# The third layer's attention weights: one operand of 128 rows that holds the whole relative bias

### What is the reference?

```python
q, k, v = split(x @ qkv_w.T + qkv_b)             # 12 heads of 16
rel_h = einsum("bnhwc,hkc->bnhwk", q, Rh)        # 32 per query
rel_w = einsum("bnhwc,wkc->bnhwk", q, Rw)        # 32 per query
bias = (rel_h[..., :, None] + rel_w[..., None, :]).reshape(b, NH, h * w, h * w)
attn = softmax(einsum("bnqd,bnkd->bnqk", q, k) * scale + bias)
out = einsum("bnqk,bnkd->bnqd", attn, v) @ proj_w.T + proj_b
```

### What was edited?

The operand of the third layer's second pass becomes 128 rows: 32 rows of the low part of the column bias, 32 of its high part, 48 of split queries, and 16 that hold the high and low parts of 8 of the 32 row-bias values (8 image rows, two tiles of keys). The column bias is taken relative to column 0, so that its two rows 0 are free and take the maxima. A head has two such operands: `qs` serves tiles 0, 1, 4 and 5, `qy` tiles 2, 3, 6 and 7, and after the first use of each GpSimd's DMA queue writes the next 8 key rows into its last 16 rows. SyncE copies 80 rows of `qs` and 32 of `rl` into `qy`, and the 32 into `qs` once the first pass of the head is done; the maxima go to both operands, after these copies have landed. ScalarE copies the high part of the row bias a second time, into `rl`. The keys are loaded twice, with different one-hot rows. The matmul of `rl` by `hot` is gone, and with it the zeroing of the rest of `rl`. The one-hot and far rows go through device memory, and `rl` has three buffers for four.

```diff
 BR = 6 * HD
+RLB = 3
 THREE = (3, 2, 1)
...
 HEAD_IN = {"A": 16 * 2, "C": 16 * 3, "D": 16 * 2}
-MAX_IN = 16 * MR
+MAX_IN = {"A": 16 * MR, "C": 16 * (2 * MR + 3), "D": 16 * MR}
+KEY_ROWS = 8
+SLOT = POS + PARTS
+HOT = POS + W + 2 * KEY_ROWS
+ORDER_H = KEY_ROWS * (np.arange(H) % (H // KEY_ROWS)) + np.arange(H) // (H // KEY_ROWS)
+ROWS_IN = {"A": 16 * NBUF, "C": 16 * (NBUF + 8), "D": 16 * (NBUF + 8 + 8)}
 STORE_OUT = 16 * 3
...
     tok = np.arange(N)
-    hot = np.concatenate([np.arange(H)[:, None] == tok[None, :] // W,
-                          np.arange(W)[:, None] == tok[None, :] % W]).astype(np.float32)
-    c["onehot"] = hot
+    column = np.arange(W)[:, None] == tok[None, :] % W
+    column_or_max = column | (np.arange(W)[:, None] == 0)
+    key_row = np.arange(KEY_ROWS)[:, None] == tok[None, :] // W % KEY_ROWS
+    c["onehot"] = np.concatenate([ORDER_H[:, None] == tok[None, :] // W, column, column_or_max,
+                                  key_row, key_row]).astype(np.float32)
     start = np.clip(np.arange(H) - WIN // 2, 0, H - WIN)
     seen = (np.arange(H)[:, None] >= start[None, :]) & (np.arange(H)[:, None] < start[None, :] + WIN)
     far = np.where(seen, 0.0, BIG).astype(np.float32)
-    c["far"] = np.concatenate([far[:, tok // W], far[:, tok % W]]).astype(np.float32)
+    c["far"] = np.concatenate([far[ORDER_H][:, tok // W], far[:, tok % W]]).astype(np.float32)
...
             m.dtw = sb(first, "dtw", [R, KD, CP])
-            m.hot_in = sb(first, "hot_in", [POS, N])
+            m.hot_in = sb(first, "hot_in", [HOT, N])
             m.far_in = sb(first, "far_in", [POS, N])
+            m.hot = sb(first, "hot", [HOT, N], F32R)
+            m.far = sb(first, "far_rows", [POS, N], F32R)
             m.spread_in = sb(first, "spread_in", [CP, NG, P])
             m.rel_in = [sb(first, f"rel_in{i}", [BR, H, H]) for i in range(2)]
             m.rel_t = m.spread_in[:, 0:N // P, :].rearrange("p a (b c) -> p (a b) c", c=H)
         with ExitStack() as relative:
-            m.rl = [sb(relative, f"rl{i}", [WIDE, N], F32R) for i in range(NBUF)]
+            m.rl = [sb(relative, f"rl{i}", [WIDE, N], F32R) for i in range(RLB)]
+            m.qy = [sb(relative, f"qy{i}", [P, N], F32R) for i in range(2)]
             m.qb = [sb(relative, f"qb{i}", [BR, N], BF16) for i in range(NBUF)]
...
-    return MAX_IN * NH // 2 * ATTN.index(L)
+    return sum(MAX_IN[K] for K in ATTN[:ATTN.index(L)]) * NH // 2
...
         out = claim(("scores", n))
-        qs, ks = m.qs[h % NBUF], m.ks[h % NBUF]
+        qs, ks = m.qs[h % NBUF], m.ks[h % (2 if L == "C" else NBUF)]
         if i == 0:
...
                 pe.wait_ge(m.pos_zero, 2 * NBUF)
-            if h == 0 and L == "C":
-                pe.wait_ge(m.hot_in_ks, 16 * NBUF)
-            if h == 0 and L == "D":
-                pe.wait_ge(m.far_in_qs, 16 * NBUF)
+            if h == 0 and L in ("C", "D"):
+                pe.wait_ge(m.rows_in, ROWS_IN[L])
         for f in range(2):
...
         h, i = divmod(g, steps)
-        qs, ks = m.qs[h % NBUF], m.ks[h % NBUF]
+        qs, ks, rows = m.qs[h % NBUF], m.ks[h % NBUF], ROWS
         if i == 0:
-            pe.wait_ge(m.h.nm_in[h % 2], maxima_before(L) + MAX_IN * (h // 2 + 1))
+            pe.wait_ge(m.h.nm_in[h % 2], maxima_before(L) + MAX_IN[L] * (h // 2 + 1))
             if h == 0 and L == "A":
-                pe.wait_ge(m.ones_in, 16 * NBUF)
+                pe.wait_ge(m.rows_in, ROWS_IN[L])
+        if L == "C":
+            ks, rows = m.ks[2 + h % 2], P
+            if i // 2 % 2:
+                qs = m.qy[h % 2]
+            if i == 0:
+                pe.wait_ge(s.keys_in[h % 2], 16 * (h // 2 + 1))
+                pe.wait_ge(s.first_slots, 32 * (h + 1))
+            if i in (4, 6):
+                pe.wait_ge(s.next_slots, 16 * (2 * h + i // 2 - 1))
         for f in range(2):
             t, q0, nq = (2 * i + f, *queries[2 * i + f]) if L == "D" else (i, f * HF, HF)
             if g:
                 pe.wait_ge(s.pt, 2 * (g - 1) + f + 1)
             elif f == 0:
                 claim("weights")
-            last = nc.tensor.matmul(m.wps[:, f, 0:nq], ks[0:ROWS, t * P:(t + 1) * P],
-                                    qs[0:ROWS, q0:q0 + nq], start=True, stop=L != "C")
-            if L == "C":
-                if g == 0 and f == 0:
-                    pe.wait_ge(m.rest_zero, NBUF)
-                last = nc.tensor.matmul(m.wps[:, f, 0:nq], m.hot[:, t * P:(t + 1) * P],
-                                        m.rl[h % NBUF][:, q0:q0 + nq], start=False, stop=True)
-            last.then_inc(s.st_ps, 1)
+            nc.tensor.matmul(m.wps[:, f, 0:nq], ks[0:rows, t * P:(t + 1) * P],
+                             qs[0:rows, q0:q0 + nq], start=True, stop=True).then_inc(s.st_ps, 1)
...
         act.wait_ge(s.rq_ps, 2 * h + axis + 1)
+        if axis == 0:
+            nc.scalar.activation(m.rl[h % RLB][0:H, :], m.ring[0:H, slot[("relative", h, axis)], :], ACT.Copy)
         nc.scalar.activation(m.qs[h % NBUF][axis * H:(axis + 1) * H, :].rearrange("p (r c) -> p r c", r=H),
...
         if h >= 2:
-            act.wait_ge(m.h.nm_in[h % 2], maxima_before(L) + MAX_IN * (h // 2))
+            act.wait_ge(m.h.nm_in[h % 2], maxima_before(L) + MAX_IN[L] * (h // 2))
         nc.scalar.activation(m.nm[h % 2][:, 0, :], maxima_of(m, L, h, slot), ACT.Copy,
                              scale=-1.0).then_inc(s.nm_hi, 1)
     def send_maxima(h):
         act.wait_ge(s.nm, h + 1)
+        if L == "C":
+            act.wait_ge(m.h.nm_in[h % 2], rows_landed(h))
         for r in range(MR):
-            dst, src = m.qs[h % NBUF][ROW_M + r:ROW_M + r + 1, :].bitcast(F32), m.nm[h % 2][:, r, :].bitcast(F32)
-            act.dma_start(dst.rearrange("r (t n) -> r t n", t=NT), src).then_inc(m.h.nm_in[h % 2], 16)
+            dst, src = maximum_row(m, L, m.qs[h % NBUF], r), m.nm[h % 2][:, r, :].bitcast(F32)
+            act.dma_start(dst, src).then_inc(m.h.nm_in[h % 2], 16)
...
         dve.wait_ge(s.rq_hi, 2 * h + axis + 1)
-        rows = slice(axis * H, (axis + 1) * H)
-        hi = m.qs[h % NBUF][rows, :].bitcast(F32).rearrange("p (r c) -> p r c", r=H)
-        lo = m.rl[h % NBUF][rows, :].rearrange("p (r c) -> p r c", r=H)
+        hi = m.qs[h % NBUF][axis * H:(axis + 1) * H, :].bitcast(F32).rearrange("p (r c) -> p r c", r=H)
+        lo = m.rl[h % RLB][(axis + 1) * H:(axis + 2) * H, :].rearrange("p (r c) -> p r c", r=H)
         nc.vector.tensor_tensor(lo, by_image(m.ring[0:H, slot[("relative", h, axis)], :], axis), hi,
...
+def rows_landed(h):
+    return maxima_before("C") + MAX_IN["C"] * (h // 2) + 16 * 3
+def maximum_row(m, L, tile, r):
+    row = (H, 0)[r] if L == "C" else ROW_M + r
+    return tile[row:row + 1, :].bitcast(F32).rearrange("r (t n) -> r t n", t=NT)
 def collect(nc, eng, m, L, h):
...
 def attn_pool(nc, pool, m, L):
+    s = m.s[L]
+    steps = STEPS[L]
+    def key_rows(dst, h, f):
+        src = m.rl[h % RLB][f:2 * H:H // KEY_ROWS, :].bitcast(F32)
+        return pool.dma_start(dst[SLOT:P, :].bitcast(F32), src)
+    def first(h):
+        pool.wait_ge(s.rq, 2 * h + 1)
+        if h >= 1:
+            pool.wait_ge(s.first_slots, 32 * h)
+        if h >= 2:
+            pool.wait_ge(s.st_ps, 2 * steps * (h - 1))
+        key_rows(m.qs[h % NBUF], h, 0).then_inc(s.first_slots, 16)
+        key_rows(m.qy[h % 2], h, 1).then_inc(s.first_slots, 16)
+    if L == "C":
+        first(0)
     for h in range(NH):
-        collect(nc, pool, m, L, h)
+        if L == "C":
+            if h + 1 < NH:
+                first(h + 1)
+            pool.wait_ge(s.st_ps, 2 * (steps * h + 2))
+            key_rows(m.qs[h % NBUF], h, 2).then_inc(s.next_slots, 16)
+            if h:
+                collect(nc, pool, m, L, h - 1)
+            pool.wait_ge(s.st_ps, 2 * (steps * h + 4))
+            pool.wait_ge(s.next_slots, 16 * (2 * h + 1))
+            key_rows(m.qy[h % 2], h, 3).then_inc(s.next_slots, 16)
+        else:
+            collect(nc, pool, m, L, h)
+    if L == "C":
+        collect(nc, pool, m, L, NH - 1)
...
         sp.dma_start(q[ROW_Q:ROW_M, :], m.qkd[0, :, rows, :]).then_inc(m.h.heads[u], 16)
-        sp.dma_start(k[ROW_Q:ROW_M, :], m.qkd[1, :, rows, :]).then_inc(m.h.heads[u], 16)
-    def maxima(h):
+        if L != "C":
+            sp.dma_start(k[ROW_Q:ROW_M, :], m.qkd[1, :, rows, :]).then_inc(m.h.heads[u], 16)
+        elif h < 2:
+            keys(h, m.ks[h]).then_inc(m.h.heads[u], 16)
+    def keys(h, tile):
+        return sp.dma_start(tile[ROW_Q:ROW_M, :].bitcast(F32), m.qkd[1, :, h * HD:(h + 1) * HD, :])
+    def other_operand(h):
+        sp.wait_ge(s.rq, 2 * h + 2)
+        if h >= 2:
+            sp.wait_ge(s.st_ps, 2 * steps * (h - 1))
+        keys(h, m.ks[2 + h % 2]).then_inc(s.keys_in[h % 2], 16)
+        sp.dma_start(m.qy[h % 2][H:SLOT, :].bitcast(F32),
+                     m.qs[h % NBUF][H:SLOT, :].bitcast(F32)).then_inc(m.h.nm_in[h % 2], 16)
+        sp.dma_start(m.qy[h % 2][0:H, :].bitcast(F32),
```

(88 more changed lines are left out.)

### Where does the old version spend its time?

One profiled execution on the slowest core, in us unless ns is written; L12 is line 12 of the kernel. 1 busy time (PEld: TensorE's weight loads), 2 busy tenths in 40 slices (PEclk: granted clock), 3 DMA queues, 4 the chain that ended last, 5 costly groups with the idle time before them and its releaser, 6 DMA issues.

```text
span 980.0 us, 12074 instructions; the slowest of 8 cores (971.6 to 980.0 us)
## 1 busy us (share of the span) xinstructions
PE 834.2 (85%) x4686; PEld 430.0 (44%) x4686; DVE 608.9 (62%) x579; ACT 422.6 (43%) x718; POOL 226.6 (23%) x197
## 2 busy tenths in 40 slices
PE   6779999999956576784788589999999999778898
PEld 2445555544323222222213356666666643433443
DVE  3776777732748898899965386666666604344542
ACT  1316776762235343343212315555546550235551
POOL 3000009300006476584621000111211111002231
PEclk8959999999985788796899759999999999969989
DMA  4361222000015455454541450101100002431201
GB/s 101 118 190 33 71 76 67 24 7 7 0 51 125 124 124 140 120 123 125 131 74 40 161 187 25 32 29 47 38 29 29 5 8 45 146 128 59 63 25 38
DMA packets 29160, 72.60 MB, mean 74 GB/s; under 512 B 7632, under 2 KB 10744, under 8 KB 29104
## 3 DMA queue, kind: packets, MB, share of 16 engines
q1 hardware_dynamic: 25008, 68.53, 25.3%
q0 software_dynamic: 3456, 1.68, 0.8%
q10 hardware_dynamic: 640, 1.62, 0.5%
HBM read 48.00 MB, written 18.87 MB: 68 GB/s over the span
## 4 chain that ended last, share of the span: by engine, by line
PE 32%; DMA 9%; DVE 5%; ACT 2%; issue 1%; POOL 1%; SPq 1%; ACTq 0%; DVEq 0%; POOLq 0%
PE ring L818 7%; PE ring L788 5%; PE px L848 5%; PE ring L823 4%; DMA oc<-os 3%; PE ring L765 3%; DMA ks<-qk_split 3%; PE px L857 2%; PE ring L732 1%; DVE mx L1126 1%; PE px L1394 1%; DMA dts<-dt_rows 1%; PE ring L675 1%; PE ring L725 1%; POOL dn L1231 1%
## 5 line engine op out<-in xcount | busy, mean ns | idle before, releaser
L1126 DVE TENSOR_REDUCE mx<-ring 128x1 f32<-128x1024 f32 (+1 forms) x240 | 265.5, 1139 | 134.9 <-PE ring L788 134.5
L991 ACT ACTIVATE pt<-ring 128x512 f32<-128x512 f32 (+1 forms) x480 | 249.8, 571 | 153.4 <-PE ring L818 86.2
L818 PE MATMUL ring<-qs,ks 114*128 114x512 f32 (+1 forms) x480 | 186.1, 433 | 13.1 <-DMA qs<-nm 7.0
L788 PE MATMUL ring<-ks,qs 112*128 112x512 f32 (+1 forms) x480 | 153.7, 436 | 24.5 <-issue 12.5
L1707 POOL TENSOR_TENSOR hc<-hs,crep 128x1024 f32<-128x1024 f32 x47 | 114.5, 2440 | 195.1 <-DVE hs L1655 188.8
L1380 PE MATMUL ring<-duh,spread 96*128 96x512 f32 x192 | 79.2, 548 | 74.0 <-DVE hs L1655 68.0
L788 PEld LDWEIGHTS ring<-ks,qs 112*128 112x128 f32 x480 | 93.9, 212 | 79.5 <-issue 37.3
L1655 DVE TENSOR_TENSOR_SCAN hs<-dts,ring 128x1024 f32<-128x1024 f32 x48 | 109.7, 2286 | 28.9 <-ACT dts L1536 26.7
L818 PEld LDWEIGHTS ring<-qs,ks 114*128 114x128 f32 x480 | 87.8, 194 | 88.5 <-ACT pt L991 61.9
L848 PE MATMUL px<-pt,vo 128*32 128x256 f32 x1536 | 103.6, 387 | 0.0
L1380 PEld LDWEIGHTS ring<-duh,spread 96*128 96x128 f32 x192 | 43.2, 244 | 133.7 <-DVE hs L1655 102.2
(11 more groups left out here) (179 smaller groups left out, 779.0 us busy)
## 6 DMA issues: line engine op xcount, KB each, us to landing
dts<-dt_rows SPq DMA_DIRECT2D x48, 512.0 KB
qk_split<-hi SPq DMA_DIRECT2D x24, 384.0 KB, 4.8
qs<-qk_split SPq DMA_DIRECT2D x36, 192.0 KB
ks<-qk_split SPq DMA_DIRECT2D x36, 192.0 KB
qk_split<-lo SPq DMA_DIRECT2D x12, 384.0 KB, 9.7
qb<-q_parts SPq DMA_DIRECT2D x12, 192.0 KB
dt_rows<-xn ACTq DMA_DIRECT2D x4, 384.0 KB, 3.0
q_parts<-part SPq DMA_DIRECT2D x2, 576.0 KB, 5.7
```

The costliest lines, as they stand in the source:

```text
L788: last = nc.tensor.matmul(out[:, f * HF:f * HF + nk], qs[0:ROW_M, t * P:(t + 1) * P], ks[0:ROW_M, k0:k0 + nk], start=True, stop=True)
L818: last = nc.tensor.matmul(m.wps[:, f, 0:nq], ks[0:ROWS, t * P:(t + 1) * P], qs[0:ROWS, q0:q0 + nq], start=True, stop=L != "C")
L991: nc.scalar.activation(m.pt[g % PTB][:, f * nq:(f + 1) * nq], m.wps[:, f, 0:nq], ACT.Exp, scale=1.0 if L == "C" else HD ** -0.5).then_inc( ...
L1126: nc.vector.tensor_reduce(out, ps, AX.X, ALU.max).then_inc(s.mx_used, 1)
```

### How fast was the old version?

| | |
|---|---|
| median of 3 runs | 980.72 us |
| profiled execution, its own time | 981.83 us |
| span of its slowest core (core 2) | 980.0 us (others from 971.6) |
| busy, of the span | PE 85%, DVE 62%, ACT 43%, POOL 23% |
| second pass of the third layer | 587 to about 807 us |
| in it, `rl` by `hot` | 192 matmuls, each some 0.4 us from start to modelled end |
| granted clock, 600 to 720 us | 1.00 |
| granted clock, 540 to 600 us | 0.70 and 0.67 |
| in 30 us of it (630 to 660) | PE 30.0 us, DVE 19.3, ACT 17.6, POOL 5.0 |

### What happened to the run time?

Slower: a run takes 3.1% more time than it did.

The changed kernel takes 1020.02 us (median of 4 runs, 1011.64 to 1039.16) where the kernel before takes 980.29 in the same session. The ratio to before is 1.031, 95% interval 1.028 to 1.035: 30 us slower, where 24 us faster was forecast.

A forecast was written before the change was run, and what follows sets the result against it. The prediction took TensorE to bound the kernel around the change. From 980.7 us it took 25 for the heads and 5 for the last pairs and added 7 for the rewrites: about 957 us, range 944 to 973.

The forecast's parts named there:

- 30 saved and 7 given back: Third layer's second pass: 25 us over 12 heads plus 5 from the last pairs saved; 7 us lost to 24 rewrites.
- The saving of a plain pair: Third layer: two steps without the `rl` by `hot` matmuls fall from 4.09 to 3.17 us, about 0.9 us less.
- The saving per head: Third layer: about 7 of 8 steps save 0.45 us each, minus 1.0 us: 2.1 us a head, 25 over 12.
- longer ScalarE chain: Around the relative scores: one more ScalarE copy of 32x1024 adds about 1.0 us; weight matmuls saved beside it bring nothing.
- The rewrites: Key rows of steps 4 and 6: landing 2.1 us after issue, plus 0.6 to issue; 24 at 0.3 us, 7 us.
- The forecast's own way to slower: Each of 24 rewrites 2.5 us late, 60 us standstill against 30 gained, about 1011 us; slower by over 1% given 0.07.
- The maxima: Third layer: they wait for two landings but are wanted only some 9 us after being ready, so should arrive in time.

### Why was the prediction wrong?

The main cause of the measured outcome is that the change put transfers onto the path that TensorE waits for, while the matmuls it took away no longer set the pace once they were gone. In the third layer's second pass, with the transfers that rewrite key rows within a head left out, the pass takes 212.6 us; as changed, with them, 229.7; before the change, 219.7. So the rewrites cost 17 us there and the rest of the change brings 7, where the forecast had 30 saved and 7 given back. Of the 17, 12.6 go when nobody waits for the rewrites, and 4.5 more when they are not sent. Another 17 us were lost outside the pass, where the forecast had nothing: 9.5 ahead of it, 5.4 at its end, 2.2 in the fourth layer.

- **The saving of a plain pair was right.** It was forecast that two steps take about 0.9 us less, since the first layer runs the same matmuls in 3.17 us for 4.09. Without the rewrites, the two pairs of a head that are away from the relative scores take 3.18 and 3.41 us for 4.09 and 4.11, means over the cores and the eight heads with relative scores from the second on.
- **The saving per head was not.** The forecast gave seven of eight steps 0.45 us each and charged 1.0 us for the added ScalarE copy, 2.1 us a head. Without the rewrites these eight heads together take 154.4 us for 155.0, so they save nothing; 6.5 of the 7.1 us come from the last three heads, which have no relative scores beside them. What the two plain pairs save is lost in the other two: the pair with the relative scores takes 8.14 us for 6.87, and the one behind it 4.57 for 4.31. Three causes show. TensorE waits 1.24 us for VectorE ahead of the second axis; VectorE returns ring slots late after a subtraction of 1.22 us and three maxima in 3.49; and the relative scores wait for the coming head's keys, 2.5 us a core in all and up to 1.7 at once, as these keys now have two buffers for four. The last is a cost that the forecast had at nothing. The longer ScalarE chain was real (4.22 us for 3.37 from the first to the second axis), but taking the added copy away shortened the pass by only 3.5 us, because the wait for keys then grew to 9.5 us a core.
- **The rewrites were priced at 0.3 us each, 7 us in all; TensorE waited 25.4 us for them in the mean of the cores (19.9 to 29.7).** This is the term that was missed most plainly. The landing was taken as 2.1 us, from a 4 KB transfer. The same 64 KB take a median of 2.2 us where SyncE moves nothing beside them. The first rewrite of a head, for step 4, takes a median of 5.1 us (3.7 to 6.3) beside SyncE's copy of 128 KB and key load of 192 KB, which on core 0 are issued within 2 us behind it; 3.8 us were to be had. The second, for step 6, lands after a median of 4.0 us beside what is left of these transfers, and GpSimd issues it a median of 2.3 us after the step that frees its rows, since it collects the outputs of the head before and waits for the first one to land. With SyncE's copies cut to one row the wait for the first rewrite fell from 14.4 to 3.2 us, that for the second stayed at about 13, and the kernel took 1.9% more than before instead of 3.1%. The key load was still there, and the second rewrite still took 4.4 us beside it, but 2.2 in the last three heads, where no keys are loaded. Sending the rewrites where nobody waits gave a ratio of 1.020, leaving them out 1.0155. The forecast's own way to slower, 2.5 us late each and 1011 us, named the mechanism and overshot it: 1.1 us each in the mean. That its 1011 us lies beside the measured time is luck, as of its 30 us saved 7 came, and the 17 us outside the pass were not in it.
- **The maxima, forecast to arrive in time, did so in the steady part, but not at the first head.** The second pass starts 9.5 us later. The copies into the second operand are issued while the stores of queries and keys are still moving and are there 9 to 11 us after the last is issued, and ScalarE waits for them in its own queue before it sends the maxima. TensorE waits at the same time for the keys of the third head, whose load has to wait for a buffer. With that wait moved behind the relative scores the pass started only 2.3 us earlier on average, as ScalarE still stood still for 11.7 us behind the copies; on two of the eight cores it started 6 and 12 us earlier. The two together hold the start, then; no run removed both.
- **The end of the layer was not in the sum.** From the end of the pass to the next layer's first projections it takes 28.7 us for 23.3. The fourth layer's rows now come from device memory, with one-hot rows and ones besides, and are under way when the last head's outputs are collected. These 16 KB transfers land after 4.0 us for 1.6, and the reciprocal that needs them starts 2.1 us later. TensorE stands still for 2.7 to 3.2 us ahead of the matmuls that use it (at most 0.6 before), its granted clock then falls to 0.5, and the eight matmuls of the closing projection take 6.7 us for 3.7, on every core. That is 3.0 of the other 3.3 us. No run took this apart; the traces of all eight cores agree on it.

The timeline of core 0 before, then of core 4 after:

```profile
810.81 1.92 POOL L1226 DMA_DIRECT2D oc<-os  x4
...
813.93 0.94 DVE L1145 RECIPROCAL rdn<-dn 48x128 f32<-48x128 f32 x1 [28.87 <-DMA oc<-os]
...
815.02 1.96 PE L725 MATMUL ring<-rdn,sel 48*96 48x128 f32 x16 [0.49 <-DVE rdn L1145]
...
816.90 3.67 PE L732 MATMUL ring<-oc,proj_wC 96*96 96x512 f32 x8
```

```profile
826.34 1.93 POOL L1250 DMA_DIRECT2D oc<-os  x4
...
831.94 0.94 DVE L1158 RECIPROCAL rdn<-dn 48x128 f32<-48x128 f32 x1 [29.68 <-DMA oc<-os]
...
833.03 1.96 PE L734 MATMUL ring<-rdn,sel 48*96 48x128 f32 x16 [2.97 <-DVE rdn L1158]
...
834.92 7.04 PE L741 MATMUL ring<-oc,proj_wC 96*96 96x512 f32 x8
```

The windows of the same two cores within that projection (the granted clock is the third figure from the end):

```profile
817.00:820.00 3.00, 3.00 (x8) 1.14 (x9) 2.54 (x4) 0.00 (x0) 0.00 (x0) 1.00 0.02 5
```

```profile
836.00:841.00 5.00, 5.00 (x8) 1.58 (x7) 2.71 (x4) 0.00 (x0) 0.00 (x0) 0.50 0.00 0
```

The granted clock of 600 to 780 us fell from 0.99 to 1.00 to 0.88 to 0.92, and its price within the pass was not isolated. Without the rewrites, the pair behind the relative scores takes 4.05 us where its clock was full (16 of 64) and 4.75 in the mean of the others; part of these 0.7 us can be the stop itself. One idle matmul a head in a stop raised the clock by 0.03 and left the pass where it was (213.0 for 212.6 us), but the wait for keys grew meanwhile from 2.5 to 5.9 us a core, so the run does not show that the lower clock costs nothing.

The Trainium skill, "DMA: Bandwidth & Descriptors", section "Anatomy of one DMA", gives a GpSimd-issued transfer about 2.0 us fixed plus its bytes at some 436 GB/s, an estimate of 2.2 us for 64 KB. The quiet landings, with a median of 2.2 us, agree; the loaded ones of 5.1 and 4.0 us do not. The same page, section "Issuing engines are not separate DMA queues", says that transfers issued by different engines interleave on the same DMA engines; the first rewrite, whose wait fell from 14.4 to 3.2 us when SyncE's copies shrank, agrees. So does the second, which lands after 4.4 us beside SyncE's key load and after 2.2 us without it.

What stays open: what the pass would gain with the key load moved away from the rewrites or with four key buffers, how much of the pass the lower clock costs, why the copies ahead of the pass take 9 to 11 us although the DMA engines of core 1 are only 10 to 20% busy from 580 to 585 us, and the 2.2 us in the fourth layer.

### What carries over to other kernels?

Before work is taken off the engine that bounds a stage, build the repeating unit again with the new durations, with every release of a buffer in it, and not only the plain step: here two of a head's four pairs of steps became 0.7 and 0.9 us shorter, and a head with relative scores no shorter at all. Fewer buffers for an operand are part of that unit: a load that can start only later shows as a wait as soon as the rest gets faster. A transfer that must land within a few steps needs its landing time from a row of the same size, issued in the same company; a row of another size from a quieter moment was wrong by about a factor of two. A wait for a landing in the queue of an engine that computes or issues further transfers holds up what stands behind it, ScalarE's copies and GpSimd's second rewrite here, and a buffer filled once per layer is worth checking at the layer's two ends, where stores and loads crowd.

### What did the runs show of the hardware?

A GpSimd-issued transfer of 64 KB (16 rows) landed after a median of 2.2 us with nothing of SyncE's beside it and of 5.1 us with 320 KB of SyncE's transfers beside it. After TensorE had stood still for 2.7 to 3.2 us at the end of the layer, its granted clock went from 1.00 to 0.5, and eight matmuls took 6.7 us for 3.7. Five idle 32-bit matmuls of 96x512 took 4.5 us at a granted clock near 1.00, 0.9 us each in two records of 0.45 us, while the fp32r ones of the score passes follow each other by 0.23 us.
